# Graph layer: h stored by blocks, table work beside the placing, first records loaded at the sort's end

## What was changed

The first two parts of the records are loaded, and their row numbers made, at the end of the sort's block, before its barrier. h is stored block by block instead of all at once beside block 12. The small table `gblk` is written and read back beside blocks 13 and 15 instead of ahead of block 0. The buffers of turned h are four instead of two. The first four blocks are normalized ahead of the lists; blocks 1 to 5 of the table are made after list 1, and the others are spread over lists 2 to 23. In the gather loop three waits are made only where a new part begins.

```diff
+        EARLY = 2
+        TURNS = 4
+        h0T_stored = [sem(f"h0T_stored{i}") for i in range(TURNS)]
-        hT = eb("hT", [M0, 2, B])
-        h1T = eb("h1T", [V, 2, B])
+        hT = eb("hT", [M0, TURNS, B])
+        h1T = eb("h1T", [V, TURNS, B])
-        FIRST_RELU = 1
+        FIRST_RELUS = 4
+        FIRST_TURNS = (1, 6)
         def relus_after(i):
-            return [b for b in range(NB) if FIRST_RELU + b // 2 == i]
+            return [b for b in range(FIRST_RELUS, NB) if (b - FIRST_RELUS) // 2 == i]
         def turned_after(i):
-            return [b for b in range(NB) if 2 + b * (NL - 2) // NB == i]
+            if i < 2:
+                return list(range(FIRST_TURNS[0] * i, FIRST_TURNS[i]))
+            rest = NB - FIRST_TURNS[1]
+            return [FIRST_TURNS[1] + k for k in range(rest) if 2 + k * (NL - 3) // rest == i]
...
             def _(sp):
-                sp.wait_ge(s["gblk_ready"], 1)
-                sp.dma_start(gblk_dram.rearrange("j p -> p j"), gsm_i[:, :], ...)
-                sp.wait_ge(s["gblk_stored"], 16)
-                sp.dma_start(gblk_i[0:1, :], ...).then_inc(s["gblk_loaded"], 16)
-                sp.wait_ge(s["gblk_loaded"], 16)
                 for b in range(NB):
-                    slot = b % 2
+                    slot = b % TURNS
+                    sp.wait_ge(s["h_ready"], 2 * b + 2)
+                    for r0, r1 in SPLITS:
+                        sp.dma_start(hv[r0:r1, b, :], h_sb[r0:r1, b, :]).then_inc(s["h_stored"], 16)
+                        sp.dma_start(tv[r0:r1, b, ZH:TW], h_sb[r0:r1, b, M0:D]).then_inc(s["vectors_stored"], 16)
                     sp.wait_ge(s["hT_copied"], 2 * b + 2)
                     sp.dma_start(h0t_dram[b, :, :], hT[:, slot, :]).then_inc(h0T_stored[slot], 16)
                     sp.wait_ge(s["tab_copied"], b + 1)
                     for r0, r1 in SPLITS:
                         sp.dma_start(tv[r0:r1, b, 0:ZH], tab[r0:r1, b % TABS, 0:ZH]).then_inc(tab_stored[b % TABS], 16)
-                    if b == 12:
-                        sp.wait_ge(s["h_ready"], 2 * NB)
-                        for r0, r1 in SPLITS:
-                            sp.dma_start(hv[r0:r1, :, :], h_sb[r0:r1, :, :]).then_inc(s["h_stored"], 16)
-                            sp.dma_start(tv[r0:r1, :, ZH:TW], h_sb[r0:r1, :, M0:D]).then_inc(s["h_stored"], 16)
+                    if b == 13:
...
+                    if b == 15:
...
+                for r in range(RING):
+                    sp.wait_ge(scattered[r], 16 * SPLIT * ((NL - r + RING - 1) // RING))
+                for c in range(EARLY):
+                    load_records(sp, c)
...
             def _(pool):
-                for r in range(RING):
-                    pool.wait_ge(scattered[r], 16 * SPLIT * ((NL - r + RING - 1) // RING))
             def _(act):
+                act.wait_ge(s["norm_ready"], 1)
+                for b in range(FIRST_RELUS):
+                    relu(b)
                 for i in range(NL):
...
                 stage_list(NL - 1)
                 copy_table(NB - 1)
+                for c in range(EARLY):
+                    make_indices(act, c)
...
             def _(sp):    # second block
-                for c in range(len(LOADS) - 1):
+                for c in range(EARLY, len(LOADS) - 1):
...
             def _(pool):  # second block
-                    pool.wait_ge(q["indices_made"], load_of(g) + 1)
+                    if g in LOADS:
+                        pool.wait_ge(indices_made, load_of(g) + 1)
```

More of the change, by code:

```diff
@@ L101, in gnn_layer, with load_records, make_indices @@
         gblk_i = sb("gblk_i", [P, NJ * P], i32)
+        rec_all = sb("rec_all", [P, NT, REC])
+        idx = sb("idx", [P, NT], i32)
+        LOADS = (0, 4, 16, 40, 80, 130, 180, NG)
+        EARLY = 2
+        recs_loaded = [sem(f"recs_loaded{i}") for i in range(len(LOADS) - 1)]
+        indices_made = sem("indices_made")
+        slots_of = rec_dram[0:DUMP, :].rearrange("r (j f) -> (r j) f", f=REC).rearrange(
+            "(g p j) f -> p g (j f)", p=P, j=GT)
+        def load_records(eng, c):
+            g0, g1 = LOADS[c], LOADS[c + 1]
+            eng.dma_start(rec_all[:, g0 * GT:g1 * GT, :].rearrange("p (g j) f -> p g (j f)", j=GT),
+                          slots_of[:, g0:g1, :]).then_inc(recs_loaded[c], 16)
+        def make_indices(eng, c):
+            eng.wait_ge(recs_loaded[c], 16)
+            ts = slice(LOADS[c] * GT, LOADS[c + 1] * GT)
+            eng.activation(idx[:, ts], rec_all[:, ts, 1], ACT.Copy).then_inc(indices_made, 1)
         s = {n: sem(n) for n in (
@@ L107, in gnn_layer @@
             "lists_built", "combos_marked", "products_by_pool_built", "lists_summed", "sums_copied_out", "lists_turned", "lists_staged", "means_ready", "squares_ready", "std_ready",
-            "norm_ready", "h_ready", "h_stored", "gblk_ready", "gblk_stored", "gblk_loaded", "ranked", "rows_spread",
+            "norm_ready", "h_ready", "h_stored", "vectors_stored", "gblk_ready", "gblk_stored", "gblk_loaded", "ranked", "rows_spread",
             "U_zeroed", "U_loaded", "U_scaled", "U_ready", "h_turned", "hT_copied", "tab_ready", "tab_copied", "x_added")}
-        h0T_stored = [sem(f"h0T_stored{i}") for i in range(2)]
+        TURNS = 4
+        h0T_stored = [sem(f"h0T_stored{i}") for i in range(TURNS)]
         early = ExitStack()
@@ L259, in _ @@
                     zeros[:, None, :].broadcast_to([P, pieces, ZCOL])).then_inc(s["zero_sent"], 16)
-                sp.wait_ge(s["gblk_ready"], 1)
-                sp.dma_start(gblk_dram.rearrange("j p -> p j"), gsm_i[:, :], allow_slow_non_contiguous=True
-                             ).then_inc(s["gblk_stored"], 16)
-                sp.wait_ge(s["gblk_stored"], 16)
-                sp.dma_start(gblk_i[0:1, :], gblk_dram.rearrange("j p -> (j p)").rearrange("(o n) -> o n", o=1)
-                             ).then_inc(s["gblk_loaded"], 16)
-                sp.wait_ge(s["gblk_loaded"], 16)
                 hv = h_dram.rearrange("(b p) f -> p b f", p=B)
@@ L277, in _ @@
                         sp.dma_start(tv[r0:r1, b, 0:ZH], tab[r0:r1, b % TABS, 0:ZH]).then_inc(tab_stored[b % TABS], 16)
-                    if b == 12:
-                        sp.wait_ge(s["h_ready"], 2 * NB)
-                        for r0, r1 in SPLITS:
-                            sp.dma_start(hv[r0:r1, :, :], h_sb[r0:r1, :, :]).then_inc(s["h_stored"], 16)
-                            sp.dma_start(tv[r0:r1, :, ZH:TW], h_sb[r0:r1, :, M0:D]).then_inc(s["h_stored"], 16)
-                sp.wait_ge(s["h_stored"], 64)
+                    if b == 13:
+                        sp.wait_ge(s["gblk_ready"], 1)
+                        sp.dma_start(gblk_dram.rearrange("j p -> p j"), gsm_i[:, :], allow_slow_non_contiguous=True
+                                     ).then_inc(s["gblk_stored"], 16)
+                    if b == 15:
+                        sp.wait_ge(s["gblk_stored"], 16)
+                        sp.dma_start(gblk_i[0:1, :], gblk_dram.rearrange("j p -> (j p)").rearrange("(o n) -> o n", o=1)
+                                     ).then_inc(s["gblk_loaded"], 16)
+                for r in range(RING):
+                    sp.wait_ge(scattered[r], 16 * SPLIT * ((NL - r + RING - 1) // RING))
+                for c in range(EARLY):
+                    load_records(sp, c)
+                sp.wait_ge(s["gblk_loaded"], 16)
+                sp.wait_ge(s["h_stored"], 32 * NB)
+                sp.wait_ge(s["vectors_stored"], 32 * NB)
                 for i in range(TABS):
                     sp.wait_ge(tab_stored[i], 32 * ((NB + TABS - 1 - i) // TABS))
-                for i in range(2):
-                    sp.wait_ge(h0T_stored[i], 16 * ((NB + 1 - i) // 2))
+                for i in range(TURNS):
+                    sp.wait_ge(h0T_stored[i], 16 * ((NB + TURNS - 1 - i) // TURNS))
             @block.gpsimd
@@ L409, in copy_turned @@
                 def copy_turned(b):
-                    slot = b % 2
+                    slot = b % TURNS
                     act.wait_ge(s["h_turned"], b + 1)
-                    if b >= 2:
-                        act.wait_ge(s["tab_ready"], b - 1)
-                        act.wait_ge(h0T_stored[slot], 16 * (b // 2))
+                    if b >= TURNS:
+                        act.wait_ge(s["tab_ready"], b - TURNS + 1)
+                        act.wait_ge(h0T_stored[slot], 16 * (b // TURNS))
                     act.activation(hT[:, slot, :], psH[0:M0, 0:B], ACT.Copy).then_inc(s["hT_copied"], 1)
@@ L452, in _ @@
                     for b in relus_after(i):
-                        act.wait_ge(s["norm_ready"], 1)
                         relu(b)
@@ L498, in multiply_block @@
                         pe.wait_ge(s["tab_copied"], b - 1)
-                    h0, h1, to = hT[:, slot, :], h1T[:, slot, :], psTab[0:B, slot, :]
+                    h0, h1, to = hT[:, b % TURNS, :], h1T[:, b % TURNS, :], psTab[0:B, slot, :]
```

(22 more changed lines are left out.)

## The computation

```python
h = jnp.maximum(_layernorm(x, axis=-1), 0.0)
row, col = (edge_index[0], edge_index[1])            # src, dst
xj0, xj1 = _split(node_features[col])                # gather of h by edge
m0, m1 = _tp(xj0, xj1, e0, e1, wm000, wm011, wm101, wm110)
d0, d1 = _lin(xj0, xj1, lm0, lm1)
msgs = _merge(m0 + d0, m1 + d1)
agg = jax.ops.segment_sum(msgs, row, num_segments=N) # sum by source node
a0, a1 = _split(agg)
u0, u1 = _tp(x0, x1, a0, a1, wu000, wu011, wu101, wu110)
ud0, ud1 = _lin(x0, x1, lu0, lu1)
return x + node_features + _merge(u0 + ud0, u1 + ud1)
```

## Where the time went without the edit

| what | value |
|---|---|
| median of three runs | 1150.78 us |
| profiled execution, its time and span | 1155.16 us, 1153.3 us |
| busy over the span: PE, DVE, ACT, POOL | 1015.3, 956.2, 730.0, 896.1 us |
| 434 gathers on POOL (L767), busy | 424.6 us |
| DVE's waits for list sums, 60 to 200 us | 21.0 us in 13 waits |
| last scatter on POOL | 200.91 us, takes 0.96 us |
| scatters, median from issue to landing | 2.2 us |
| loads of the two first parts of the records, issue to landing | 2.0 and 3.1 us |
| last store of the table issued | 200.24 us |

### Profiler output for the unedited kernel

One profiled execution on the slowest core, in us unless ns is written; L12 is line 12 of the kernel. 1 busy time (PEld: TensorE's weight loads), 2 busy tenths in 40 slices (PEclk: granted clock), 3 DMA queues, 4 the chain that ended last, 5 costly groups with the idle time before them and its releaser, 6 DMA issues. The chain is left out here.

```text
span 1153.3 us, 23794 instructions
## 1 busy us (share of the span) xinstructions
PE 1015.3 (88%) x7538; PEld 863.4 (75%) x7538; DVE 956.2 (83%) x1620; ACT 730.0 (63%) x2040; POOL 896.1 (78%) x755
## 2 busy tenths in 40 slices
PE   0389988387998899899899899989999999999998
PEld 0389978387998898898899888975666666666665
DVE  8989862477977787778778787867999999999997
ACT  4425322565766666676666666626888888888884
POOL 2058867577777777777777777749999999999996
PEclk9979999599999999999999999996999999999998
DMA  6011432998666666666666666643333333333330
GB/s 161 0 31 46 119 85 61 136 256 237 181 179 178 180 183 179 180 178 181 178 181 179 180 179 181 183 122 76 85 84 85 84 84 84 84 84 84 84 85 9
DMA packets 96173, 148.48 MB, mean 129 GB/s; under 512 B 54281, under 2 KB 71876, under 8 KB 96092
## 3 DMA queue, kind: packets, MB, share of 16 engines
q0 software_dynamic: 29440, 100.86, 31.0%
q1 hardware_dynamic: 66652, 46.62, 18.3%
HBM read 134.42 MB, written 13.01 MB: 128 GB/s over the span
## 5 line engine op out<-in xcount | busy, mean ns | idle before, releaser
L767 POOL DMA_INDIRECT Z<-table,idx x434 | 424.6, 978 | 134.3 <-issue 119.4
L823 PE MATMUL G_part<-Z,O 128*125 128x192 f32 x1736 | 462.6, 349 | 68.5 <-DVE G L856 42.6
L823 PEld LDWEIGHTS G_part<-Z,O 128*125 128x125 f32 x1736 | 265.1, 193 | 81.8 <-issue 44.8
L824 PE MATMUL G_part<-Z,O 128*125 128x96 f32 x1736 | 314.2, 263 | 0.0
L824 PEld LDWEIGHTS G_part<-Z,O 128*125 128x125 f32 x1736 | 312.2, 192 | 0.0
L794 ACT ACTIVATE O<-node_numbers,rec_all 128x250 f32<-128x250 f32 x434 | 194.5, 495 | 181.4 <-PE G_part L824 181.3
L972 ACT ACTIVATE pairs<-agg,hs 125x64 f32<-125x64 f32 x784 | 201.7, 337 | 0.0
L797 ACT ACTIVATE O<-O,one 128x500 f32<-128x500 f32 x217 | 154.5, 712 | 7.1
L1137 POOL TENSOR_TENSOR q<-hs,agg 125x1024 f32<-125x1024 f32 x75 | 142.3, 1924 | 13.7 <-ACT agg L960 11.5
L838 DVE TENSOR_TENSOR rv<-Z,rec_all 128x192 f32<-128x192 f32 x217 | 77.7, 358 | 88.7 <-DMA Z<-table,idx 85.0
L844 DVE SCALAR_TENSOR_TENSOR Z<-Z,rec_all 128x160 f32<-128x160 f32 x434 | 146.0, 377 | 0.0
(11 more groups left out here) (168 smaller groups left out, 1374.3 us busy)
## 6 DMA issues: line engine op xcount, KB each, us to landing
hb<-h0t_dram SPq DMA_DIRECT2D x50, 500.0 KB, 6.0
Z<-table,idx POOLq DMA_INDIRECT x434, 3.5
table<-tab SPq DMA_DIRECT2D x25, 154.0 KB
hx_sb<-in_x SPq DMA_DIRECT2D x1, 1750.0 KB
h_dram<-h_sb SPq DMA_DIRECT2D x1, 1750.0 KB
hs<-h_dram SPq DMA_DIRECT2D x25, 70.0 KB
out<-res SPq DMA_DIRECT2D x25, 70.0 KB
rec_dram<-zeros SPq DMA_DIRECT2D x1, 1302.0 KB, 7.3
```

The lines of the kernel that those rows point to most:

```text
L767: pool.indirect_dma_start(Z[:, slot, j, 0:TW], None, table, bass.IndirectOffsetOnAxis(ap=idx[:, t:t + 1], axis=0)).then_inc(gathered[slot] ...
L823: pe.matmul(to, of, Z[:, slot, j, 0:GW], start=j == 0, stop=False)
L824: last = pe.matmul(to[:, M0:D], of, Z[:, slot, j, TW:ZW], start=False, stop=j == GT - 1)
```

## Timing with the edit

New time over old: 0.9861, so faster.

The changed kernel takes 1136.37 us (median of 4 runs, 1133.51 to 1139.64), the kernel before 1152.27 us beside it: ratio 0.9861, 95% interval 0.9824 to 0.9899, so 15.9 us less (by the interval, 11.6 to 20.3). The profiled execution took 1139.64 us with a span of 1137.7 us, 15.6 us less than before.

What follows compares the result with a forecast made beforehand. The prediction took TensorE to bound the sort from 60 to 196 us and GpSimd the gathering after it. Its terms, -6 - 4 + 2 = -8, gave 1143 us, range 1136 to 1150.

Steps and rivals of the forecast that it cites:

- That the end moves with the first gather: Gathering stage: GpSimd's 434 gathers take 0.98 us each, about 0.30 us issue between; end follows first gather's start, 210.47 us.
- The stall in the lists: Sort's lists: ScalarE's 7.1 us wait behind the bulk store loses 6.2 us; four buffers and store by blocks remove it, -6.
- Five blocks beside the placing and the lower clock: Before the third sum: five blocks there delay it to 64 to 68 us but relieve later lists; net -1 to -8, likeliest -4.
- The boundary: Between sort and gathering: scatter, load and row numbers before the barrier, GpSimd's two constants behind it; +2 us.
- The waits taken out of the gather loop: Gather loop: the removed waits were hidden in the issue time; 0 us.
- The strongest way to the other side: Sort: five chained blocks keep TensorE's clock low, delay lists 8 us or more; 1155 us with boundary's cost; slower chance 0.08.

## Looking back

### Why the prediction was right and its sum too small

The kernel became 15.9 us faster, and all of it is there when the gathering starts: the first gather began 16.14 us earlier (194.33 instead of 210.47 us), and the gathering itself took 556.3 us instead of 556.8. The forecast was 8 us, half of that. That the range (1136 to 1150 us) held the time of 1136.37 us, by 0.4 us, is in part luck: the most that the forecast's own terms allowed was 12 us (-6, -8 and +2), and what carried the time beyond that was a boundary that gave time where the forecast had it cost time, and a fall of the clock that went away for a reason nobody has found. The direction and the term of the stall were right by their mechanism.

- **That the end moves with the first gather** was right: GpSimd's gathers set the second stage, and 16.14 us at their start became 15.6 us of the span in the two traces.
- **The stall in the lists, -6 us**, was right in mechanism and size. The bulk store of h kept SyncE's queue for 11.3 us (136.02 to 147.30), the store of turned h came behind it, and ScalarE had only two buffers. The loss of 6.2 us was 4.46 us of idle TensorE and 1.7 us of lower clock behind it. With four buffers as the only change the kernel before became 6.84 us faster, its first gather came 6.24 us earlier and the wait was gone. With the bulk store and two buffers put back into the changed kernel the wait was back and cost 8.2 us in the lists. Only the reading of the remedy was loose: "four buffers and a store by blocks should remove it", where either alone does.
- **Five blocks beside the placing and the lower clock, -4 us, the likeliest of -1 to -8**, was sized too small: up to the last scatter it measures -7.4, near the end of the forecast's -1 to -8. The chain was well priced (2.7 us for a block at the higher clock, 3.5 at the lower, for 2.8 and 3.9 forecast; third sum at 65.4 us, forecast 64 to 68), and each block taken from the lists left them 1.55 us shorter, for 1.4 forecast. With the five blocks spread over the lists again the last list sum ended 3.1 us later and the last scatter 3.75 us later; that is the blocks' share. The other 3.7 us are the clock between the third and the fifth list sum: before, it fell a second time at about 68 us and the fourth sum took 5.74 us; in the changed kernel, and also without the blocks in the gap, it did not, and the sum took 3.66. The forecast had 2 to 5 us of slow clock go by way of the blocks; it went without them, so that part of the sum was right by its size and not by its mechanism.
- **The boundary, +2 us**, was wrong in sign, and this is the step that failed: it measures -2.5 (8.60 us from the last scatter to the first gather before, 6.08 after). The forecast set scatter, load, row numbers and barrier one after another. The traces show that the barrier opens 4.6 us after GpSimd's last instruction, whether or not anything is loaded in that time, and load and row numbers fit under it. With all records loaded behind the barrier, GpSimd was still idle for 4.60 us, and from the last scatter to the first gather it took 7.72 us, 1.64 more than in the changed kernel. The rest is GpSimd's idle time itself, 5.38 us before and 4.60 after; the wait for the scatters was moved from GpSimd to SyncE, but that this shortened it was not tried by itself. The trace of the kernel before had shown it: GpSimd ran no instruction for 5.38 us at the barrier, and SyncE, with no load to issue yet, waited there for 5.2 us.
- **The waits taken out of the gather loop, 0**, agrees with the gathering's 556.3 us against 556.8; it was not tried by itself.

The main cause of the outcome is thus the closing of TensorE's idle and slow time in the sort, 13.6 us of the 16.1 up to the last scatter: 6.2 by the stall behind the bulk store, 3.7 by the clock, 3.8 by the five blocks; the boundary gives 2.5. The strongest way to the other side that the forecast named, that chained blocks keep the clock low and delay the lists by 8 us, happened in part: the third sum did start 5.5 us later, at the lower clock. But the fourth started only 1.5 us later than before, because between the two TensorE no longer stood still for 1.90 us and its clock did not fall again, and GpSimd kept pace with the faster lists: its last scatter ended 13.6 us earlier, TensorE's last sum 13.0.

What stays open is why the second fall of the clock is absent once the other work is reordered. Both traces of the old order show it, to within 0.02 us; none of the six traces of the new order does. Only one of these six has the same idle times as before (10.07 and 1.90 us), so that chance has a part in it is not excluded; the 3.7 us are read from that one trace. It differs from the old order in one thing that the traces do show, the moments at which the clock changed: there the clock first fell at about 53.9 us and rose at 64.1, so that TensorE worked 1.9 us before it stood still for 1.90 us; in both traces of the old order it fell at 54.7 and rose at 65.0, 1.4 us before it stood still. These moments shift from trace to trace also where TensorE's work is the same: over the five traces with the blocks beside the placing the clock fell between 55.3 and 57.4 us and rose between 67.7 and 70.4. So the fall may have gone by such a shift as well as by the order of work; no run separates the two. Between the orders lie the earlier normalizing of h and the other stores; which of them shifts the clock was not tried.

### What to carry to other kernels

A bulk DMA costs more than its own bytes when it shares its issuing queue with small stores that free a ring of buffers: as a rule of thumb from these runs, compare the time for which it holds the queue (11.3 us here) with the number of buffers times the period of their use: two of 5.13 us were too few, four were enough. Either more buffers or smaller stores will do. Before pricing a load ahead of a barrier as serial, find the engine that arrives last and when it did its last work; what fits between the two is free (here 4.6 us, of which the load and the row numbers left less than half a microsecond). Dependent blocks put into another stage's idle time are worth it even where they overrun it, if what they leave behind lies on the engine that bounds the rest: here the third list sum started 5.5 us later and the last one ended 3.1 us earlier than without them.

### What the runs showed of the hardware

- GpSimd needed 4.60 us from its last instruction to its first behind the barrier in five of the eight traces (after scatters by indirect DMA), the others 4.91 (there the load ended last), 5.37 and 5.38 (there GpSimd itself waited for the scatters). What it does in that time no trace shows.
- A single issue of the bulk store held SyncE's queue for 4.28 and 5.95 us, the one ahead of them for 0.34.
- TensorE's clock fell after 4.8 us of idleness in the middle of the lists (the next sum took 5.95 us instead of 3.66), and after 4.46 us in the kernel before (4.58 us). Beside the placing it fell during the 10 us of idleness, at about 55 us, and also in the changed kernel, at about 56 us, where no idle time was longer than 1.06 us. In the old order it came back at about 65 us and, after 1.9 us of idleness more, fell again at about 68; in the one trace of the new order with the same idle times it did not fall again. In five traces with the same work on TensorE there, the rise came between 67.7 and 70.4 us.
- The granted clock in settled stretches was 0.50 or 1.00, that is 1.2 or 2.4 GHz. The Trainium skill, TensorE: Matmul & The Clock Gate, Part 1: The HAM clock gate, names these two levels, and says that the number of slow matmuls at a start varies from run to run. The traces agree with the first. They agree with the second in the first list sum, which follows 18 us of idleness and took between 5.17 and 6.74 us in the six traces of the new order, whose work on TensorE is the same up to there. The list sums of the two traces of the old order, though, agree to within 0.02 us up to the stall.
